# Graph attention on one core: SyncE fetches every sixth group's last tile instead of every eighth's, with byte offsets, and ScalarE's queue loads the edge attributes

### What is the reference?

```python
h = jnp.maximum(_layernorm(x, axis=-1), 0.0)
for l in range(L):                                    # L = 2, D = 64, H = 4
    Qh, Kh, Vh = h @ wq, h @ wk, h @ wv               # each (n, H, DH)
    Eh = edge_attr @ we
    s = jnp.sum(Kh[src] * Qh[dst] * Eh, axis=-1, keepdims=True) / np.sqrt(DH)
    score = jnp.exp(jnp.clip(s, -5.0, 5.0))
    msg = Vh[src] * score
    wV = jax.ops.segment_sum(msg, dst, num_segments=n)
    Z = jax.ops.segment_sum(score, dst, num_segments=n)
    h_attn = (wV / (Z + 1e-06)).reshape(n, D)
    h1 = layer_norm(h + (h_attn @ wo + bo), g1, be1)
    ffn = jax.nn.relu(h1 @ w1 + b1) @ w2 + b2
    h = layer_norm(h1 + ffn, g2, be2)
return x + h
```

### What was edited?

The tile is now that of every sixth group, so 32 tiles of a layer go to SyncE instead of 24, in parts of 21 or 22 rows per group. The row numbers are multiplied by 512 on GpSimd, once, ahead of the first layer, and SyncE addresses the table as one line of bytes. The parts of the list stand 32 numbers apart. The attributes are issued by ScalarE, four groups ahead. Two buffers of the opening stage now share the attributes' memory, and the count of landed rows has a semaphore per layer. Loops of SyncE and VectorE are unrolled by three passes instead of four.

```diff
-TILE_EVERY = 8
-SP_TILES = GROUPS // TILE_EVERY
-SP_ROWS = P // TILE_EVERY
+TILE_EVERY = 6
+ROUND = 3
+ROUNDS = ITERS // ROUND
+SP_TILES = 2 * ROUNDS
+SP_PART = [P * c // TILE_EVERY for c in range(TILE_EVERY + 1)]
+SP_STRIDE = 32
+ROW_BYTES = 2 * D * 4
...
-            def fetch_rows(l, t, j, s, first_quad, last_quad):
+            def fetch_rows(l, t, j, s, first_round, last_round):
...
+                table = kv_table[l].rearrange("n c -> (n c)").bitcast(U8).unsqueeze(0)
...
                 for c in parts:
-                    _, rows = nc.values_load_multi_w_load_instructions(
-                        sp_all[0:1, bass.ds(k * P + c * SP_ROWS, SP_ROWS)],
-                        engines=[mybir.EngineType.SP], min_val=0, max_val=NP_ - 1,
+                    _, starts = nc.values_load_multi_w_load_instructions(
+                        sp_all[0:1, bass.ds((k * TILE_EVERY + c) * SP_STRIDE, SP_PART[c + 1] - SP_PART[c])],
+                        engines=[mybir.EngineType.SP], min_val=0, max_val=(NP_ - 1) * ROW_BYTES,
                         skip_runtime_bounds_check_because="an edge's source is a node, so below N")
-                    for r, row in enumerate(rows):
-                        p = c * SP_ROWS + r
-                        sp.dma_start(sp_kv[p:p + 1, tile % 2, :], kv_table[l][bass.ds(row, 1), :])\
-                            .then_inc(sp_kv_fetched[tile % 2], 16)
+                    for p, start in zip(range(SP_PART[c], SP_PART[c + 1]), starts):
+                        sp.dma_start(sp_kv[p:p + 1, tile % 2, :].bitcast(U8), table[:, bass.ds(start, ROW_BYTES)])\
+                            .then_inc(sp_kv_fetched[l][tile % 2], 16)
...
                 for s in range(RING):
-                    n = l * GROUPS + 4 * i + s
-                    sp.wait_ge(edge_projected, done(n - RING))
-                    sp.dma_start(attr[:, s, :], attr_group(4 * i + s)).then_inc(attr_loaded[s], 16)
-                    sp.wait_ge(query_spread, done(n - 2))
+                    sp.wait_ge(query_spread, done(l * GROUPS + 4 * i + s - 2))
                     sp.dma_start(q_win[:, s % 2, :], q_table[l][bass.ds(firsts[s], WIN), :]).then_inc(q_win_loaded[s % 2], 16)
...
+            pool.wait_ge(indices_loaded, 64)
+            nc.gpsimd.tensor_scalar(sp_all[:], sp_all[:], float(ROW_BYTES), None, ALU.mult).then_inc(sp_bytes_ready, 1)
...
+            def load_attr(g, s, n):
+                act.wait_ge(edge_projected, done(n - RING))
+                act.dma_start(attr[:, s, :], attr_group(g)).then_inc(attr_loaded[s], 16)
...
                                 widen_onehot(s, n)
+                                load_attr(4 * i + s + RING, s, n + RING)
```

More of the change, by code:

```diff
@@ L34 @@
 BF16 = mybir.dt.bfloat16
+U8 = mybir.dt.uint8
 I32 = mybir.dt.int32
@@ L76 @@
 IDX_AHEAD = RING
-TILE_EVERY = 8
-SP_TILES = GROUPS // TILE_EVERY
-SP_ROWS = P // TILE_EVERY
-QUADS = ITERS // 4
-assert ITERS == 4 * QUADS + 1 and SP_TILES == 2 * QUADS and TILE_EVERY == 2 * RING
+TILE_EVERY = 6
[5 more added lines that the diff above has]
+ROW_BYTES = 2 * D * 4
+assert SP_PART[1] < SP_STRIDE and ITERS == ROUND * ROUNDS + 1 and 2 * TILE_EVERY == ROUND * RING
 PIECES = ((0, 3), (3, 6), (6, 8))
@@ L115, in gnn @@
         carry_rel = sb("carry_rel", [P, GROUPS + 1])
-        sp_all = sb("sp_all", [1, SP_TILES * P], I32)
+        sp_all = sb("sp_all", [1, SP_TILES * TILE_EVERY * SP_STRIDE], I32)
         sp_kv = sb("sp_kv", [P, 2, 2 * D])
@@ L155, in gnn @@
         c_kvq = kv[:].rearrange("p s t c -> p (s t c)")[:, 0:CH * 3 * D].rearrange("p (w c) -> p w c", w=CH)
-        c_cen = sb("c_cen", [P, CH, D])
-        c_sq = sb("c_sq", [P, CH, D])
+        flat_attr = attr[:].rearrange("p s e -> p (s e)")
+        c_cen, c_sq = (flat_attr[:, k * CH * D:(k + 1) * CH * D].rearrange("p (w d) -> p w d", w=CH) for k in range(2))
         c_tot = sb("c_tot", [P, CH])
@@ L230, in gnn @@
         q_win_loaded = [sem(f"q_win_loaded{s}") for s in range(2)]
-        sp_kv_fetched = [sem(f"sp_kv_fetched{k}") for k in range(2)]
+        sp_bytes_ready = sem("sp_bytes_ready")
+        sp_kv_fetched = [[sem(f"sp_kv_fetched{l}_{k}") for k in range(2)] for l in range(L)]
         kv_gathered = [sem(f"kv_gathered{s}") for s in range(RING)]
@@ L319, in gnn, with attr_group @@
         block = ctx.enter_context(nc.Block())
+        def attr_group(g):
+            return edge_attr_t[bass.ds(g, 1)].rearrange("a h f e -> (a h f) e")
         def window_rows(table, first, w):
@@ L369, in zero_sums @@
                                  zeros[:]).then_inc(sums_zeroed[l], 16)
-            def attr_group(g):
-                return edge_attr_t[bass.ds(g, 1)].rearrange("a h f e -> (a h f) e")
-            def fetch_rows(l, t, j, s, first_quad, last_quad):
-                ahead = 4 * j + s + 1
+            def fetch_rows(l, t, j, s, first_round, last_round):
+                ahead = RING * j + s + 1
                 tile, part = divmod(ahead, TILE_EVERY)
-                parts = (0, part) if first_quad and ahead == 1 else (part,)
-                if last_quad and tile == 2:
+                parts = (0, part) if first_round and ahead == 1 else (part,)
+                if last_round and tile == 2:
                     return
                 k = 2 * t + tile
-                if part == 0 and (tile == 2 or not first_quad):
+                table = kv_table[l].rearrange("n c -> (n c)").bitcast(U8).unsqueeze(0)
+                if part == 0 and (tile == 2 or not first_round):
                     sp.wait_ge(msg_ready, done(l * GROUPS + TILE_EVERY * (k - 2) + TILE_EVERY - 1))
@@ L385, in fetch_rows, with load_pass @@
                 for c in parts:
-                    _, rows = nc.values_load_multi_w_load_instructions(
-                        sp_all[0:1, bass.ds(k * P + c * SP_ROWS, SP_ROWS)],
-                        engines=[mybir.EngineType.SP], min_val=0, max_val=NP_ - 1,
+                    _, starts = nc.values_load_multi_w_load_instructions(
+                        sp_all[0:1, bass.ds((k * TILE_EVERY + c) * SP_STRIDE, SP_PART[c + 1] - SP_PART[c])],
+                        engines=[mybir.EngineType.SP], min_val=0, max_val=(NP_ - 1) * ROW_BYTES,
                         skip_runtime_bounds_check_because="an edge's source is a node, so below N")
-                    for r, row in enumerate(rows):
-                        p = c * SP_ROWS + r
-                        sp.dma_start(sp_kv[p:p + 1, tile % 2, :], kv_table[l][bass.ds(row, 1), :])\
-                            .then_inc(sp_kv_fetched[tile % 2], 16)
-            def load_pass(l, t, j, first_quad=False, last_quad=False, fetch=True):
-                i = 4 * t + j
+                    for p, start in zip(range(SP_PART[c], SP_PART[c + 1]), starts):
+                        sp.dma_start(sp_kv[p:p + 1, tile % 2, :].bitcast(U8), table[:, bass.ds(start, ROW_BYTES)])\
+                            .then_inc(sp_kv_fetched[l][tile % 2], 16)
+            def load_pass(l, t, j, first_round=False, last_round=False, fetch=True):
+                i = ROUND * t + j
                 _, firsts = nc.values_load_multi_w_load_instructions(
@@ L401, in load_pass @@
                 for s in range(RING):
-                    n = l * GROUPS + 4 * i + s
-                    sp.wait_ge(edge_projected, done(n - RING))
-                    sp.dma_start(attr[:, s, :], attr_group(4 * i + s)).then_inc(attr_loaded[s], 16)
-                    sp.wait_ge(query_spread, done(n - 2))
+                    sp.wait_ge(query_spread, done(l * GROUPS + 4 * i + s - 2))
                     sp.dma_start(q_win[:, s % 2, :], q_table[l][bass.ds(firsts[s], WIN), :]).then_inc(q_win_loaded[s % 2], 16)
-                    if s == 0 and not (first_quad and j < LAG):
+                    if s == 0 and not (first_round and j < LAG):
                         load_nsum(l, i - LAG, l * GROUPS + 4 * i - 2)
                     if fetch:
-                        fetch_rows(l, t, j, s, first_quad, last_quad)
+                        fetch_rows(l, t, j, s, first_round, last_round)
             def load_nsum(l, j, written, w=PAIR):
@@ L429, in _ @@
             with sp.If(bad < 1):
+                sp.wait_ge(sp_bytes_ready, 1)
                 for l in range(L):
                     wait_tables(l)
-                    for j in range(4):
-                        load_pass(l, 0, j, first_quad=True)
+                    for j in range(ROUND):
+                        load_pass(l, 0, j, first_round=True)
                         if j == 0:
                             zero_sums(l)
-                    with sp.Fori(1, QUADS - 1) as t:
-                        for j in range(4):
+                    with sp.Fori(1, ROUNDS - 1) as t:
+                        for j in range(ROUND):
                             load_pass(l, t, j)
-                    for j in range(4):
-                        load_pass(l, QUADS - 1, j, last_quad=True)
-                    load_pass(l, QUADS, 0, fetch=False)
```

(51 more changed lines are left out.)

### What did one profiled run look like?

The page is one execution under the profiler, slowest core; times in us unless marked ns, Lnnn a source line. Parts: engine busy times, 40 slices in busy tenths (PEclk is TensorE's granted clock), DMA queues, the critical chain, the costliest instruction groups (busy, mean ns, idle before and its releaser), DMA issues.

```text
span 4049.7 us, 95344 instructions
## 1 busy us (share of the span) xinstructions
PE 3071.8 (76%) x21419; PEld 2910.4 (72%) x21419; DVE 2462.7 (61%) x8678; ACT 1025.3 (25%) x2034; POOL 2935.7 (72%) x3091
## 2 busy tenths in 40 slices
PE   5687878787787778877848777777877778777776
PEld 3677777776777777777838777776777777777775
DVE  6466566666656566666635665656666666656666
ACT  4222222222222222222212222222222222222222
POOL 2777777777777777777647777777777777777774
PEclk8677777777777767677657676667666676666766
DMA  5333333333333333333223333333333333333331
GB/s 169 119 93 90 92 94 90 92 90 94 90 92 89 94 90 91 92 92 92 81 89 89 91 87 87 88 90 88 87 88 89 88 87 88 88 90 88 87 88 54
DMA packets 333269, 369.97 MB, mean 91 GB/s; under 512 B 193890, under 2 KB 231907, under 8 KB 332739
## 3 DMA queue, kind: packets, MB, share of 16 engines
q0 software_dynamic: 98496, 201.92, 18.8%
q1 hardware_dynamic: 163204, 143.21, 12.4%
q10 hardware_dynamic: 71168, 21.41, 2.2%
HBM read 328.18 MB, written 38.04 MB: 90 GB/s over the span
## 4 chain that ended last, share of the span: by engine, by line
POOL 69%; issue 23%; SPq 2%; PE 2%; DVE 2%; DMA 1%; POOLq 1%; ACT 0%; ACTq 0%; DVEq 0%
POOL kv L489 69%; SPq L392 1%; DMA sums<-zeros 0%; PE acc_bank L619 0%; PE q_bank L609 0%; POOLq L487 0%; SPq L386 0%; POOLq L485 0%; DMA q_table<-kv 0%; PE e_bank L600 0%; DMA q_table<-zeros 0%; DMA kv<-kv_table,src_slot 0%; PE e_bank L638 0%; DMA nsum<-sums 0%; PE hid_bank L561 0%
## 5 line engine op out<-in xcount | busy, mean ns | idle before, releaser
L489 POOL DMA_INDIRECT kv<-kv_table,src_slot x3078 | 2931.9, 953 | 1067.2 <-issue 1066.3
L600 PE MATMUL e_bank<-we_sb,attr 128*128 128x128 f32 x3136 | 735.0, 409 | 864.5 <-DVE prod L1096 483.9
L600 PEld LDWEIGHTS e_bank<-we_sb,attr 128*128 128x128 f32 x3136 | 635.6, 300 | 917.0 <-issue 485.1
L609 PE MATMUL q_bank<-q_win,onehot_t 80*128 80x64 f32 x6272 | 977.0, 322 | 0.0
L609 PEld LDWEIGHTS q_bank<-q_win,onehot_t 80*128 80x128 f32 x6272 | 936.9, 236 | 52.6 <-issue 52.6
L1096 DVE TENSOR_TENSOR prod<-kv,e_bank 128x512 f32<-128x512 f32 (+1 forms) x392 | 266.2, 679 | 1069.3 <-DMA kv<-kv_table,src_slot 1048.7
L619 PE MATMUL acc_bank<-msg,onehot_f 128*80 128x68 f32 x6272 | 790.0, 308 | 36.1 <-ACT onehot_f L773 36.0
L619 PEld LDWEIGHTS acc_bank<-msg,onehot_f 128*80 128x80 f32 x6272 | 763.2, 223 | 36.8 <-ACT onehot_f L773 36.8
L762 ACT CAST onehot_t<-t_bank 80x1024 f32<-80x1024 bf16 x393 | 396.2, 1008 | 526.1 <-PE t_bank L593 508.5
L773 ACT CAST onehot_f<-onehot 128x640 f32<-128x640 bf16 x392 | 284.1, 725 | 468.6 <-issue 398.5
L767 ACT ACTIVATE msg<-clip 128x32 f32<-128x32 f32 x392 | 89.9, 229 | 1136.5 <-DVE clip L1115 1102.9
(11 more groups left out here) (125 smaller groups left out, 2240.0 us busy)
## 6 DMA issues: line engine op xcount, KB each, us to landing
attr<-in_edge_attr_t SPq DMA_DIRECT2D x392, 256.0 KB
sp_kv<-kv_table SPq DMA_DIRECT2D x6144, 0.5 KB
kv<-kv_table,src_slot POOLq DMA_INDIRECT x3078
sums<-carry ACTq DMA_DIRECT2D x392, 21.2 KB
q_win<-q_table SPq DMA_DIRECT2D x392, 20.0 KB
sums<-zeros SPq DMA_DIRECT2D x8, 850.0 KB, 6.9
nsum<-sums SPq DMA_DIRECT2D x94, 68.0 KB
kv_table<-kvq ACTq DMA_DIRECT2D x47, 128.0 KB
```

The costliest lines, as they stand in the source:

```text
L489: nc.gpsimd.indirect_dma_start(out=kv[:, s, t, :], out_offset=None, in_=kv_table[l][:, :], in_offset=bass.IndirectOffsetOnAxis(ap=src_slot ...
L600: last = pe.matmul(e_bank[:, t::TILES // 2, :], attr[:, s, t * P:(t + 1) * P], we_sb[:, l, :], start=True, stop=True)
L609: last = pe.matmul(q_bank[:, t, :], onehot_t[:, s % 2, t, :], q_win[:, s % 2, :], start=True, stop=True)
```

### What were the times without the change?

| what | value |
|---|---|
| median of 3 runs | 4049.92 us (4047.28 to 4050.55) |
| time of the profiled execution | 4051.53 us |
| its span in the trace | 4049.7 us |
| chain of work that ended last | POOL 69%, issue 23%, no other above 2% |
| gathers of GpSimd (POOL, L489) | 3078, from 78.9 to 4002.5 us |
| VectorE waiting at L1096 for a gather | 1048.7 us in 354 waits |
| TensorE waiting at L600 for the attributes | 336.7 us in 125 waits |
| busy shares | PE 76%, DVE 61%, ACT 25%, POOL 72% |
| DMA issues on SP's queue for single rows (L392) | 6144 |

### What did the forecast say?

The prediction took GpSimd's gathers to bound both layers: 16 fewer at 1.25 us each take 20.0 us off the chain, with opening, turn and tail unchanged and SyncE fitting. It forecast 4031 us, 0.5% faster, range 4016 to 4066 us.

### Faster or slower?

Run time went up by 1.4%.

The changed kernel takes 4105.4 us (median of 4 runs, 4103.9 to 4108.5) where the kernel before takes 4048.6 us in the same comparison: a ratio of 1.0145, with a 95% interval of 1.0133 to 1.0157. It is 1.45% slower. Its profiled execution took 4104.73 us and its span is 4102.9 us, 53.2 us more than before.

A forecast was written before the change was run, and what follows sets the result against it.

The forecast's parts named there:

- GpSimd's gathers bound the kernel, and 16 fewer are worth 20 us: Both layers: one gather starts every 1.25 us; 8 fewer per layer take 20.0 us off if nothing else becomes slowest.
- The multiplication falls into GpSimd's idle time: Opening: multiplying the row list fits before GpSimd's first gather, so the opening stays as it is.
- Byte offsets drop the register arithmetic: SyncE's row issue: 37 ns and about as much gap saved, perhaps the move too; 0.40 us becomes 0.33 or 0.26.
- the sum: SyncE's time per group: rows 7.0 or 5.6 us plus list, window, loops and sums, giving 9.6 or 8.2 us.
- A group costs SyncE 9.6 us: Layers: the higher of two SyncE estimates, 9.6 or 8.2 us, barely fitting under GpSimd's 9.79 us per group.
- 1.8 us for the list: SyncE's group: the time allowed for the longer list of row numbers, 1.8 us.
- 0.5 us for the window: SyncE's group: the time allowed for the window load, 0.5 us.
- 0.3 us for loops and sums: SyncE's group: the time allowed for loops and sums, some 0.3 us.
- The strongest way to a slower kernel: Layers: rows stay at 0.40 us or the list loads slowly; SyncE needs about 11.2 us a group, about 4600 us total.
- a miss of 0.4 us a group: Layers: SyncE's group estimate missing by only 0.4 us would give about 4090 us.
- The chance of 0.22: Whole kernel: the probability given to a slower result, beside 0.68 for faster and 0.10 for within 0.2%.
- The attributes on ScalarE's queue: Each group: issuing the attributes costs ScalarE about 0.6 us, an engine 25% busy.

### Why was the prediction wrong?

The prediction was 4031 us, faster by 0.5%, within 4016 to 4066 us; the kernel took 4105.4 us, 1.45% slower. The cause is twofold. In the layers, SyncE's work takes 10.09 us for a group (the rows, their list, the window of Q rows, the sums, and a pause of some 3.65 us once in 12 groups, at the step back of its loop), more than GpSimd's gathers, which were put at 9.79 us, so SyncE became the bound: the layers are 19.5 and 20.0 us longer. Ahead of them, the multiplication of the list on one partition held VectorE for 15.6 us and made the opening 13.8 us longer. With both taken away, the rows fetched in one block and the list multiplied on 128 partitions, the kernel took 4028.65 us. "In one block" means consecutive rows of the table instead of those that the list names, so the two kernels with it are bounds on the time and not kernels to use. The kernel before, run beside these, took 4048.6 to 4055.0 us, so the ratio to it is the fairer figure:

| what the kernel does | time, us | ratio to the kernel before | what bounds the layers |
|---|---|---|---|
| as changed | 4105.4 | 1.0145 | SyncE |
| list multiplied on 128 partitions | 4090.6 | 1.0094 | SyncE |
| every eighth group, as many rows as before | 4063.5 | 1.0030 | GpSimd |
| rows of every sixth group fetched in one block | 4042.2 | 0.9977 | GpSimd |
| list on 128 partitions, and rows in one block | 4028.65 | 0.9941 | GpSimd |
| list on 128 partitions, SyncE's loop body doubled | 4050.2 | 0.9989 | SyncE |

Point by point:

- *GpSimd's gathers bound the kernel, and 16 fewer are worth 20 us.* This held for the gathers: with the rows in one block, so that SyncE has time, and the opening short, the gain came, 22.9 us. The changed kernel itself did not get it.
- *The multiplication falls into GpSimd's idle time.* This failed: the prediction put the multiplication at nothing and left the opening as it was, by a look at GpSimd alone. GpSimd was idle, but VectorE was not, and the opening runs on VectorE. The trace shows a TENSOR_SCALAR of 14 columns that takes 15.62 us beside the 15.73 us of GpSimd's multiplication, and 0.17 us when that takes 0.35 us; the time then falls by 14.8 us, from 4105.4 to 4090.6 (17.7 us, if each is taken against the kernel before beside it). The Trainium skill, in "SBUF — State Buffer", "Who interferes with whom", says that VectorE in a two-port mode and GpSimd contend for one pair of ports, and that the one that issues second "**fully blocks** (not throttle)". The trace agrees: GpSimd's operation began at 17.84 us and ended at 33.57 us, and VectorE's began at 17.98 us and ended at 33.60 us. Which mode VectorE's operation ran in no run shows.
- *Byte offsets drop the register arithmetic, to 0.33 us a row or 0.26 us if the move goes too.* The first of the two held: the move stayed, a row takes about 0.32 us, and the rows of a group 6.98 us on average over 298 groups in the middle of the layers, against the 7.0 us of the sum.
- *A group costs SyncE 9.6 us, which fits under 9.79 us.* This is the step that failed in the layers, by the small terms: 1.8 us for the list, 0.5 us for the window, 0.3 us for loops and sums. Over those 298 groups, 1.92 us pass between the last issue ahead of the rows and the first row, where the sum had 1.8 us; the window, the sums and the gaps around them take 1.18 us, where it had 0.8 us. Together with the rows that makes 10.09 us, 0.5 us above the sum. GpSimd's group measured 9.84 us where the rows came in one block (1.257 us from gather to gather), so SyncE was 0.25 us over it.
- *What the sum passed over.* The rows read from the trace before were those of a group at a layer's start, ahead of the loop. In the loop, SyncE pauses for some 3.65 us once in 12 groups, between the last row of a trip and the first window of the next. That is some 2.8 us beyond the ordinary gap there, or about 0.23 us a group, the larger part of what the 0.3 us for loops and sums lacked. The trace before had it too: after each of 18 steps back SyncE showed no instruction for 2.4 to 3.0 us. With a body twice as long, so half as many trips, the pauses fell from 26 to 11 in some 300 groups, and the time from 4090.6 to 4050.2 us. The branch instruction itself takes 53 ns in the trace, and with the rows in one block, so a short body, SyncE goes on 0.12 to 0.14 us after it, so the pause is not the branch alone. The Trainium skill puts a compare-and-branch at about 108 ns ("Advanced Engine Details and Errata", "Control Flow Timing"); that is twice what the trace has for the instruction, and the trace decides. What SyncE waits for in the pause stays open. One sign points to the loading of instructions: in the changed kernel a packet of 8 KB on the profile's instruction queue (q14) starts 0.85 to 1.8 us after each of the 26 steps back, and with the rows in one block none starts in the 10 us after one. Which engine a packet is for the profile does not tell.
- *The strongest way to a slower kernel.* The prediction named SyncE as the engine that could become the bound, and put a miss of 0.4 us a group at about 4090 us. With the list multiplied on 128 partitions, so that only the layers were still longer, the kernel took 4090.6 us. The mechanism was seen, but that the two figures agree is luck. By the prediction's own terms 0.4 us more is 10.0 us for a group, 0.21 us above 9.79 us, and over 392 groups that is 82 us, about 4113 us. The miss was 0.5 us, GpSimd's group was longer than 9.79 us, and SyncE makes up part of the loss at each layer's end. The chance of 0.22 was too low: 0.2 us of slack in a sum of four terms, one of them an estimate of 0.3 us, is no slack.
- *The attributes on ScalarE's queue.* They were put at 0.6 us of a lightly loaded engine, and cost nothing that shows: with every eighth group and the attributes on ScalarE, the kernel took 4063.5 us, 12 us more than the kernel before beside it, and its first gather came 14.8 us later.

### What carries over to other kernels?

Before work moves from the bound to an engine with a little slack, sum that engine's loop from its steady state, over whole trips with the step back to the start, and count a margin of a few per cent as none. A queue of issues has no busy time in the profile, but its timeline shows the slack: when the engine shows no wait between one block and the next, it is full. A long operation on one partition is not free because its engine waits, as another engine may be held up by it: here VectorE's operation took 15.62 us instead of 0.17 us. Spread over 128 partitions the same multiplication took 0.35 us instead of 15.73 us.

### What did the runs show that was not expected?

- GpSimd's multiplication of 6144 int32 numbers on one partition took 15.73 us, about 2.6 ns for a number.
- The step back to the start of SyncE's loop costs about 3.65 us of its queue, some 2.8 us beyond the ordinary gap at the same place in a body; 7 fewer trips in each layer were worth some 40 us of the kernel. With a short body (90 instructions a trip instead of 614) the gap after the branch was 0.12 to 0.14 us instead of 2.4 to 3.4 us.
- Taking one register operation of 37 ns out of a row's issue took about 0.08 us from it: 0.40 us before, 0.32 us after.
